# Rotary sums, half swaps and bf16 splitting as identity matmuls in PSUM, in a two-layer cross-attention kernel

**Trace summary.** The page is one execution under the profiler, slowest core; times in us unless marked ns, Lnnn a source line. Parts: engine busy times, 40 slices in busy tenths (PEclk is TensorE's granted clock), DMA queues, the critical chain, the costliest instruction groups (busy, mean ns, idle before and its releaser), DMA issues.

```text
span 217.9 us, 3688 instructions; the slowest of 8 cores (213.0 to 217.9 us)
## 1 busy us (share of the span) xinstructions
PE 178.1 (82%) x1392; PEld 117.1 (54%) x1392; DVE 115.5 (53%) x300; ACT 77.7 (36%) x161; POOL 25.8 (12%) x29
## 2 busy tenths in 40 slices
PE   2766986877899989988696888788988688986993
PEld 1233554441344556467484633677867575355882
DVE  1877999989958987204383841070015194260001
ACT  2065022300235566772500066463341006753220
POOL 8910364000050000000000000000100000005000
PEclk9979999997559999999999799999999999996999
DMA  5980285740075200980013000008710400000001
GB/s 116 266 266 3 67 236 131 192 100 1 0 185 143 96 0 5 267 247 12 3 36 109 1 5 0 3 0 240 243 43 21 130 1 5 0 3 0 0 0 48
DMA packets 12281, 17.56 MB, mean 81 GB/s; under 512 B 1740, under 2 KB 7656, under 8 KB 12136
## 3 DMA queue, kind: packets, MB, share of 16 engines
q1 hardware_dynamic: 9416, 10.35, 17.4%
q10 hardware_dynamic: 2848, 6.97, 11.1%
HBM read 10.51 MB, written 0.26 MB: 49 GB/s over the span
## 4 chain that ended last, share of the span: by engine, by line
PE 52%; DVE 23%; issue 9%; DMA 6%; SPq 5%; ACT 2%; ACTq 0%; DVEq 0%
PE ps_o L638 10%; PE ps_work L653 7%; PE ps_exp L665 6%; PE ps_exp L602 6%; DVE swap L726 5%; SPq L393 4%; PE ps_work L559 4%; PE ps_work L443 3%; PE ps_work L494 3%; DMA KA<-part 2%; PE ps_work L645 2%; DVE rot L730 2%; DVE ps_work L792 2%; DMA xkey<-in_xk 2%; PE ps_work L474 2%
## 5 line engine op out<-in xcount | busy, mean ns | idle before, releaser
L941 ACT ACTIVATE probs<-ps_exp 128x512 f32<-128x512 f32 (+4 forms) x72 | 34.3, 501 | 71.4 <-PE ps_exp L610 49.1
L443 PE MATMUL ps_work<-ones 128*128 128x256 bf16 x274 | 37.5, 277 | 0.9 <-DVE mcol L792 0.8
L443 PEld LDWEIGHTS ps_work<-ones 128*128 128x128 bf16 x274 | 26.2, 99 | 6.7 <-DVE mcol L792 2.4
L792 DVE CUSTOM_DVE_ANT_0 ps_work<-ps_work,mask_wide 128x512 f32<-128x512 f32 x32 | 21.7, 708 | 3.0 <-PE ps_work L559 2.7
L559 PE MATMUL ps_work<-KA,Q_sa 96*128 96x512 bf16 x48 | 21.2, 451 | 1.2 <-DMA KA<-part 1.0
L653 PE MATMUL ps_work<-hT_ln,w_up 128*128 128x256 f32 x64 | 17.7, 409 | 2.4 <-issue 2.4
L844 DVE TENSOR_TENSOR x<-x,ps_exp 128x512 f32<-128x512 f32 x2 | 1.4, 686 | 33.0 <-PE ps_exp L665 33.0
L811 DVE TENSOR_REDUCE mcol<-ps_work 128x2 f32<-128x308 f32 (+2 forms) x32 | 13.1, 463 | 9.3 <-PE ps_work L566 4.7
L602 PE MATMUL ps_exp<-Q_sa,KA 98*128 98x256 bf16 (+7 forms) x128 | 17.0, 241 | 0.0
L665 PE MATMUL ps_exp<-w_down,hid 128*128 128x256 f32 x64 | 16.1, 379 | 0.0
L653 PEld LDWEIGHTS ps_work<-hT_ln,w_up 128*128 128x128 f32 x64 | 13.1, 207 | 4.8 <-issue 2.8
(11 more groups left out here) (130 smaller groups left out, 257.2 us busy)
## 6 DMA issues: line engine op xcount, KB each, us to landing
KA<-part SPq DMA_DIRECT2D x12, 256.0 KB, 3.9
Q_sa<-part SPq DMA_DIRECT2D x12, 128.0 KB, 2.7
w_up<-in_fc ACTq DMA_DIRECT2D x2, 512.0 KB, 5.7
w_down<-in_fc ACTq DMA_DIRECT2D x2, 512.0 KB, 9.7
w_down<-in_l1w ACTq DMA_DIRECT2D x2, 512.0 KB, 6.5
w_up<-in_l1w ACTq DMA_DIRECT2D x1, 1024.0 KB, 6.2
KC<-part SPq DMA_DIRECT2D x12, 80.0 KB, 6.4
Q_ca<-part SPq DMA_DIRECT2D x6, 128.0 KB, 2.4
```

The source lines that it names most:

```text
L443: pe.matmul(dst[:, 0:HALF], ones3[:, :], ones3[:, :].unsqueeze(1).to_broadcast([P, HALF // P, P]), start=True, stop=True)
L792: ins = dve.tensor_tensor_reduce(src[:, :], src[:, :], mask_wide[:, :], 1.0, NEG, ALU.add, ALU.max, dst)
L941: act.activation(dst, src, ACT.Exp, scale=SCALE).then_inc(free(s), 1)
```

**Old kernel.**

| | before |
|---|---|
| time, median of 2 runs | 219.5 us (219.36 to 219.65) |
| profiled execution, its own time | 219.72 us |
| profiled execution, span of the slowest core (cores 213.0 to 217.9) | 217.9 us |
| TensorE matmul busy | 178.1 us (82%), 1392 |
| TensorE weight load busy | 117.1 us (54%) |
| VectorE busy | 115.5 us (53%), 300 |
| ScalarE busy | 77.7 us (36%), 161 |
| GpSimd busy | 25.8 us (12%), 29 |
| chain that ended last | PE 52%, DVE 23%, issue 9%, DMA 6%, SP queue 5%, ACT 2% |

**Reference program.**

```python
def L0(x, y):                        # x (2, 1024, 256), y (2, 154, 256); 16 heads of 16
    h = ln(x, ln1);  q = (h @ sa_wq + sa_bq) * 16 ** -0.5;  k = h @ sa_wk + sa_bk;  v = h @ sa_wv + sa_bv
    x = x + attn(rope(q), rope(k), v, causal=True) @ sa_wo + sa_bo
    h = ln(x, ln2);  q = (h @ ca_wq + ca_bq) * 16 ** -0.5;  k = y @ ca_wk + ca_bk;  v = y @ ca_wv + ca_bv
    x = x + attn(rope(q), rope(k), v, causal=False) @ ca_wo + ca_bo
    return x + gelu_tanh(ln(x, ln3) @ fc1_w + fc1_b) @ fc2_w + fc2_b
def rope(u):                         # halves u1, u2 of each head; c, s by position
    return concat([u1 * c - u2 * s, u2 * c + u1 * s])
def L1(q, y):
    Q, K, V = q @ Wq.T + bq, y @ Wk.T + bk, y @ Wv.T + bv
    h = ln(attn(Q, K, V, causal=True) + q, ln4)
    return gelu(h @ W1.T + b1) @ W2.T + b2 + h
out = L1(L0(x, ctx_1024), ctx_1024)
```

**Patch.** The two products with cosine and sine are still VectorE's, now as plain multiplies over all 128 partitions. Their sum and the swap of halves are made in PSUM by two float32 matmuls, one with the identity and one with a rotated identity (`sum`). The bf16 parts are copied from that bank, and each part is taken off in the bank by a bf16 matmul with minus the identity (`cut`), the copies on ScalarE or, as `CUT_ON_DVE` lists, on VectorE. Biases of queries and keys become a matmul into the projection's bank. The step list is reordered, `stats ln1 1` among it, the first DMA is that of the bias rows, and GpSimd's constants are set up in one stretch at the start. The counts in `WARM_WAIT` are as before.

```diff
+CUT_ON_DVE = (("k", 0, 1), ("k", 1, 1), ("sa", 0, 1), ("ctxk", 0, 0), ("ctxk", 0, 1), ("ctxk", 0, 2),
+              ("ctxk", 1, 0), ("ctxk", 1, 1), ("ctxk", 1, 2))
+def pieces(unit):
+    return [(f,) for f in range(KT)] if unit[0] == "k" else [tuple(range(KT))]
+def rotary(unit):
+    return unit[0] != "la" and unit != ("ctxk", 1)
+def ring_of(s):
+    return "exp" if s[0] == "proj" and not rotary(s[1]) else RING_OF[s[0]]      # and "sum": "exp"
+def split(unit, j=0):
+    return [("sum", unit, j)] * rotary(unit) + [("cut", unit, j, 1), ("cut", unit, j, 2)]
...
-    keys = ([("table", ACT.Sqrt, 0), ("stats", "ln1", 0), ("warm", WARM_START), ("tr", "ln1", 0), ("tr", "ln1", 1),
-             ("stats", "ln1", 1)] + k[0] + [("tr", "ln1", 2), ("tr", "ln1", 3)]
-            + second(("k", 0)) + q["sa"] + second(("sa", 0)) + k[1]
-            + [("v", 0)] + second(("k", 1)) + [("v", 1), ("v", 2), ("v", 3), ("table", ACT.Exp, 0)])
+    keys = [("table", ACT.Sqrt, 0), ("stats", "ln1", 0), ("warm", WARM_START), ("tr", "ln1", 0), ("tr", "ln1", 1),
+            ("proj", k0, 0), ("proj", k0, 1), ("stats", "ln1", 1), ("sum", k0, 0), ("tr", "ln1", 2), ("cut", k0, 0, 1), ("sum", k0, 1), ("tr", "ln1", 3),
+            ("cut", k0, 0, 2), ("cut", k0, 1, 1), ("proj", q, 0), ("cut", k0, 1, 2), ("place", k0), ("proj", k1, 0), ("sum", q, 0), ("proj", k1, 1),
+            ("cut", q, 0, 1), ("sum", k1, 0), ("cut", q, 0, 2), ("place", q), ("v", 0), ("cut", k1, 0, 1), ("sum", k1, 1), ("cut", k1, 0, 2), ("cut", k1, 1, 1),
+            ("v", 1), ("cut", k1, 1, 2), ("place", k1), ("v", 2), ("v", 3), ("table", ACT.Exp, 0)]
...
-    out += [("ctxv", 0), ("tr", "ln2", 0)] + q["ca"]
-    out += second(("ca", 0)) + attention("ca", CROSS_LAG)
+    out += [("ctxv", 0), ("tr", "ln2", 0), ("proj", ("ca", 0), 0)] + split(("ca", 0)) + [("place", ("ca", 0))]
+    out += attention("ca", CROSS_LAG)
...
# TensorE, proj: after the projection's matmuls, with start=False
+                    for fi, f in enumerate(pieces(unit)[j]):
+                        row = bias3[:, BIAS_ROWS.index(wn.replace("_w", "_b")), f * P:(f + 1) * P]
...
+                        mm = pe.matmul(dst[:, fi, :], row, ones, start=False, stop=True, skip_group_check=True)
+                elif k == "sum":
...
+                    pe.matmul(dst[:, 0:cols], idf, turns[:, n % 2, 0, 0:cols], start=True, stop=False, skip_group_check=True)
+                    ready(s, pe.matmul(dst[:, 0:cols], idswap, turns[:, n % 2, 1, 0:cols], start=False, stop=True, skip_group_check=True))
+                elif k == "cut":
...
+                    pe.wait_ge(s_part[unit][i - 1], j + 1)
+                    pe.matmul(piece_of(bank(accumulated(unit, j)), unit, j), idneg[:, :], part_of(unit_nth[unit], i - 1, w)[:, fs[0]:fs[0] + len(fs), :],
+                              start=False, stop=True, skip_group_check=True).then_inc(s_less, 1)
# VectorE
-                        dve.scalar_tensor_tensor(shaped(r), shaped(src[:, 0:w]), c0(bias, f), angle(cosT, 0, P), ALU.add, ALU.mult)
-                        for lo, hi in ((0, 64), (64, 0)):
-                            ins = dve.scalar_tensor_tensor(shaped(swap[lo:lo + 64, f, 0:w]), shaped(src[hi:hi + 64, 0:w]),
-                                                           c0(bias, f, hi, hi + 64), angle(sinT, hi, hi + 64), ALU.add, ALU.mult)
...
-                            link(dve.tensor_tensor(r, r, v, ALU.add))
-                elif k == "first":
...
+                    for i, table in enumerate((cosT, sinT)):
+                        dst = turns[:, n % 2, i, 0:m * w].rearrange("p (f n) -> p f n", n=w)
...
+                            ins = dve.tensor_tensor(dst, src, table[:, t0:t0 + w].unsqueeze(1).to_broadcast([P, m, w]), ALU.mult)
...
# the copies, on ScalarE (or VectorE where CUT_ON_DVE says so)
+                if (k == "sum" or k == "proj" and not rotary(s[1])) and s[1] + (0,) not in CUT_ON_DVE:
+                    after_ready(act, s)
+                    cut_to(act, copied, s[1], s[2], 0)
+                if k == "cut" and s[1] + (s[3],) not in CUT_ON_DVE:
+                    act.wait_ge(s_less, nth[s] + 1)
+                    cut_to(act, copied, *s[1:])
```

More of the change, by code:

```diff
@@ L170, in order @@
 def order():
[L171 to L176, removed]
-    keys = ([("table", ACT.Sqrt, 0), ("stats", "ln1", 0), ("warm", WARM_START), ("tr", "ln1", 0), ("tr", "ln1", 1),
-             ("stats", "ln1", 1)] + k[0] + [("tr", "ln1", 2), ("tr", "ln1", 3)]
-            + second(("k", 0)) + q["sa"] + second(("sa", 0)) + k[1]
-            + [("v", 0)] + second(("k", 1)) + [("v", 1), ("v", 2), ("v", 3), ("table", ACT.Exp, 0)])
+    k0, k1, q = ("k", 0), ("k", 1), ("sa", 0)
@@ new lines, in order @@
+    cx = [("ctxk", l) for l in range(2)]
+    keys = [("table", ACT.Sqrt, 0), ("stats", "ln1", 0), ("warm", WARM_START), ("tr", "ln1", 0), ("tr", "ln1", 1),
[3 more added lines that the diff above has]
+            ("v", 1), ("cut", k1, 1, 2), ("place", k1), ("v", 2), ("v", 3), ("table", ACT.Exp, 0)]
@@ L181, in order @@
     out = keys + attention("sa", SA_LAG, [[("load", n)] for n in SA_LOADS],
-                           [[t] for t in cx[0] + second(("ctxk", 0))] + [[("load", n)] for n in TAIL_LOADS])
+                           [[t] for t in [("proj", cx[0], 0)] + split(cx[0]) + [("place", cx[0])]] + [[("load", n)] for n in TAIL_LOADS])
     out += [("table", ACT.Sqrt, 1), ("tr", "oT_sa", 0), ("wo", "sa"), ("stats", "ln2", 0), ("table", ACT.Exp, 1)]
-    out += [("ctxv", 0), ("tr", "ln2", 0)] + q["ca"]
-    out += second(("ca", 0)) + attention("ca", CROSS_LAG)
+    out += [("ctxv", 0), ("tr", "ln2", 0), ("proj", ("ca", 0), 0)] + split(("ca", 0)) + [("place", ("ca", 0))]
@@ L186, in order @@
+    out += attention("ca", CROSS_LAG)
     out += [("table", ACT.Sqrt, 2), ("tr", "oT_ca", 0), ("wo", "ca"), ("stats", "ln3", 0), ("table", ACT.Gelu_apprx_tanh, 0)]
-    out += cx[1][:-1] + [("ctxv", 1), ("tr", "ln3", 0)] + [("load", n) for n in MLP_LOADS]
-    out += mlp(0)[:6] + cx[1][-1:] + second(("ctxk", 1)) + [("load", "up1")] + mlp(0)[6:] + [("table", ACT.Exp, 2)]
-    out += [("tr", "x3", 0)] + q["la"] + second(("la", 0)) + attention("la", CROSS_LAG)
+    out += [("proj", cx[1], 0)] + [("ctxv", 1), ("tr", "ln3", 0)] + [("load", n) for n in MLP_LOADS]
@@ L190, in order @@
+    out += mlp(0)[:6] + split(cx[1]) + [("place", cx[1])] + [("load", "up1")] + mlp(0)[6:] + [("table", ACT.Exp, 2)]
+    out += [("tr", "x3", 0), ("proj", ("la", 0), 0)] + split(("la", 0)) + [("place", ("la", 0))] + attention("la", CROSS_LAG)
     out += [("table", ACT.Sqrt, 3), ("addatt",), ("stats", "ln4", 0), ("table", ACT.Gelu, 0), ("tr", "ln4", 0)]
@@ L207, in build @@
         if s[0] in RING_OF and not (s[0] == "down" and s[2]) and s[:2] != ("warm", 0):
-            r = RING_OF[s[0]]
+            r = ring_of(s)
             use[s] = used[r] = used.get(r, -1) + 1
-    units_of = [s[1] for s in ORDER if s[0] == "first"]
+    units_of = [s[1] for s in ORDER if s[0] == "place"]
     unit_nth = {s: i for i, s in enumerate(units_of)}
-    rotated = [s for s in units_of if s != ("sa", 0)]
+    turned = [s for s in ORDER if s[0] == "proj" and rotary(s[1])]
     items = {s[1:]: i for i, s in enumerate(s for s in ORDER if s[0] == "row")}
@@ L298, in build @@
         s_xn = sem("xn_ready")
-        s_part = {s: [sem("part%d_" % i + "_".join(map(str, s))) for i in range(3)] for s in units_of}
-        s_rot = {s: sem("first_part_off_" + "_".join(map(str, s))) for s in units_of}
+        s_part = {s: [sem("part%d_" % i + "_".join(map(str, s))) for i in range(2)] for s in units_of}
+        s_less = sem("part_taken_off")
         s_put = {s: sem("placed_" + "_".join(map(str, s))) for s in units_of}
@@ L345, in part_of, with accumulated, piece_of, cut_to @@
             return part[:, n % 2, i, 0:KT * w].rearrange("p (f n) -> p f n", f=KT)
[L347 to L351, removed]
+        def accumulated(unit, j):
+            return ("sum" if rotary(unit) else "proj", unit, j)
+        def piece_of(a, unit, j):
+            w, fs = width_of(unit), pieces(unit)[j]
+            return a[:, 0:len(fs) * w].rearrange("p (f n) -> p f n", n=w)
+        def cut_to(eng, op, unit, j, i):
+            n, w, fs = unit_nth[unit], width_of(unit), pieces(unit)[j]
+            if n >= 2:
+                eng.wait_ge(s_put[units_of[n - 2]], 16 * NPROD)
+            ins = op(part_of(n, i, w)[:, fs[0]:fs[0] + len(fs), :], piece_of(bank(accumulated(unit, j)), unit, j))
+            ins.then_inc(free(accumulated(unit, j)) if i == 2 else s_part[unit][i], 1)
         pv_of = {s[1:]: nth[s] for s in ORDER if s[0] == "pv"}
@@ L360, in _ @@
             half = CH // P // 2
+            sp.dma_start(brow[:, :], rows).then_inc(s_rows, 16)
             sp.dma_start(xkey[:, 0:half, :], tiles(xk)[:, 0:half, :]).then_inc(s_xkey[0], 16)
-            sp.dma_start(idf[:, :], ident).then_inc(s_ident, 16)
+            sp.dma_start(idw[:, :], ident).then_inc(s_ident, 16)
```

(95 more changed lines are left out.)

103 lines of the change are left out of this document (36 added, 67 removed).

**Predicted.** The prediction took VectorE at the start and the queries' splitting and placing before cross-attention as bounds, with TensorE's added work lengthening both: 219.5 + 11.5 + 4.4 + 2 - 1 gives 236.5 us, range 228 to 244.

**After the run.** New time over old: 1.210, so slower.

The changed kernel takes 264.1 us (median of 11 runs), the kernel before 218.8: ratio 1.210, 95% interval 1.203 to 1.216. That is 45.2 us more, and outside the range of 228 to 244.

A forecast was written before the change was run, and what follows sets the result against it.

The forecast's parts named there:

- VectorE's work leaves a path on which TensorE's takes its place: Start, before self-attention: over half of VectorE's rotary work goes, TensorE's list becomes 32 us; first maxima at 53, plus 11.5 us.
- TensorE's own work: Start: a 32 us list on TensorE from 14.5 us, reaching the first maxima at 46.5 at best, against 41.4.
- copies between cuts: Start, on TensorE: waiting for copies between the cuts adds about 3 us ahead of the first maxima.
- The late statistics: Start: second half's statistics behind the first keys' products; normalised rows at about 27 instead of 17.4, TensorE idles some 4 us.
- GpSimd's constants: Start of the kernel: the prediction gives their setup no term and lets TensorE's list begin at 14.5 us.
- Fillers behind the cuts: Before cross-attention: the 70 fillers, started at 108.4 before, come behind the cuts and last until 122: plus 4.4 us.
- Second layer and context keys: Second layer and context keys: about 2 us more of matmuls and waits.
- what was to be absorbed: About 1 us of the added time, taken off the total.
- The sum of 236.5: Whole kernel: 219.5 + 11.5 + 4.4 + 2 - 1 gives 236.5 us; slower by over 2% given 0.90.

**Why the prediction was right in its direction and wrong in its size.**

The main cause of the 45 us is in two parts. About 20 us is TensorE's clock: the granted clock fell to 0.81 of full speed at 42.5 us and stayed there for 160 us. With TensorE's idle stretch near 26 to 30 us filled by 36 constant matmuls, two of five executions had no core fall and took 243.8 and 245.2 us, beside 264.2 for the changed kernel on the same chip; with the step of the statistics moved ahead, which removes the stretch, no core fell and the kernel took 242.1. The other 24.5 us are a longer path without that fall, read on a core that did not fall against a core of the kernel before with the same mean clock, so good to a few microseconds: 18.5 of them are there by self-attention's first maximum (the start of its row maxima on VectorE), 1.4 more by the queries' projection of cross-attention, 4.1 in the wait ahead of its first maximum and 0.5 behind it.

- **VectorE's work leaves a path on which TensorE's takes its place: right.** VectorE fell from 115.5 to 95.4 us busy and the kernel became slower; TensorE, on the core without the fall, rose from 178.1 to 197.4. The forecast of 1.8 us for a float32 sum of 512 columns was met (two matmuls 0.86 us apart, 1.7 us in all at full clock). The ten sum matmuls of the start hold TensorE for 12 us, half-clock stretch included, where 9 were reckoned. With the statistics and the memset of the next two points ahead again, the first maximum came at 49.7 us, where the forecast's terms without the late statistics (46.5 for TensorE's own work, and 3 for copies between cuts) give 49.5.
- **The late statistics: the mechanism right, the cost too small.** The change moves the second half's statistics behind the products of the first keys. Forecast was some 4 us of idle TensorE; it was 3.9. What the forecast missed is what comes behind the stretch: half clock, 1.2 GHz, from some 29 to 36 us, by which a sum took 3.4 instead of 1.7 us. With the statistics ahead the first maximum came 6.9 us sooner (53.0 instead of 59.9): 4.1 of the later start, 2.8 of the half clock. The forecast had the first maxima at 53, though its own terms (46.5, 4 and 3) add up to 53.5.
- **GpSimd's constants: overlooked.** The forecast priced their move at nothing. The 6.9 us memset, moved from 2.2 to 6.4 us, lay across VectorE's first reciprocal and its neighbour, which took over 4 us instead of about 1; the first projection started 3.7 us later, of which the forecast had 0.4. With the memset alone put back the reciprocal took 0.7 us and the kernel 261.1. In all three kernels the reciprocal ended 0.03 us behind the memset (9.11, 9.74 and 13.31 us).
- **Fillers behind the cuts: right.** The 70 constant matmuls ahead of cross-attention's scores now start behind the cuts and end after the placing. Forecast plus 4.4 us, measured plus 4.1.
- **Second layer and context keys: right but for what was to be absorbed.** Forecast 2 us less 1; the two stretches that hold them grew by 1.9, less than two cores of one kernel differ by.
- **The sum of 236.5: wrong by a term that was not in it.** Every duration was taken from rows at full clock. The path alone would have been 219.5 + 24.5 = 244.0, at the upper end of the range, 7.5 us over the forecast, of which the memset makes 3.3 and the half-clock stretch 2.8. The step that failed most is the unsaid one, that the clock would stay as it was: it cost another 20 us.

Why the clock falls is settled only in part. Float32 density alone is not it: the kernel before with ten dead float32 identity matmuls added ran TensorE without a gap for 22 us at clock 1.00 and took 223.0 us; bf16 sums in the changed kernel left the low level in place at 261.5. In this order of steps the idle stretch makes the fall far more frequent, as filling it shows (36 of 40 cores low without the fillers, 6 of 40 with them), and as the earlier statistics show (none of 32, on a chip where the kernels with the memset ahead and with bf16 sums had 32 of 40 and 32 of 32 low). But an artificial idle stretch of 5.1 us in the order with early statistics brought the low level to 6 of 48 cores only, on another chip, so the stretch is not sufficient. It is not necessary either: one pair of cores fell in three of five filled executions, and on that other chip the kernel before, whose longest wait of TensorE in the first 60 us of its trace is 1.8 us, had 28 of 56 cores low. What it acts together with, perhaps the load with which all cores start again, was not isolated.

On the memset, the Trainium skill says in "SBUF — State Buffer", section "SBUF: two separate sides", that VectorE in a two-port mode and GpSimd share an exclusive lock, and that the second to come is held for the other's whole instruction. By that rule the trace agrees: VectorE's instructions began inside the memset and ended 0.03 us behind it. No run here shows in which mode they ran, nor whether the reciprocal was held itself or only by the instruction ahead of it on VectorE.

What the mended kernel says of the change itself: with the statistics and the memset ahead and fewer fillers it still takes 235.2 us against 219.1. Before, from 24 to 46 us VectorE was busy 21.5 of 22 us and TensorE 17.9, so TensorE had only 4 us of room there for 9 us of sums.

**What to carry to other kernels.**

Work moved from an engine that bounds a stage to one that is nearly as full there has to be summed on the receiver first, in its own durations: here a sum by two float32 identity matmuls cost 1.7 us for 512 columns, and with three side effects of the change mended the kernel was still 16 us slower. When a step list is shared by all engines, moving one step (the statistics) or one constant's setup (the memset) moves it on every engine; and filler matmuls have to stand where the wait is now, not where it was. Look at the granted clock of all cores before reading any path: a reorder of the same instructions was worth 22 us here, most of it clock.

**What the runs showed of the hardware.**

- A granted TensorE clock of 0.81 from 42.5 to about 203 us, on most cores of the changed kernel (90 of 112, and 36 of 40 on a chip where it was run again), entered some 7 us after the clock came back from 0.5 behind a 4 us idle stretch. With the memset ahead, all six cores that fell in the profiled execution did so between 38 and 39.5 us, 6 to 8 us after they had come back. In the kernel before with dead work, 22 us of gapless float32 and bf16 matmuls stayed at 1.00.
- Pairs of cores fall together: in three executions of the kernel with the idle stretch filled, cores 4 and 5 alone were at 0.83 to 0.86, and in one of the changed kernel cores 0 and 1 were at 0.84 while cores 2 and 3 stayed at 0.94. The chips differ: on one, the unchanged kernel before had 28 of 56 cores at this level and took 229.5 us instead of 219.
- A GpSimd memset of 2 partitions by 8192 words (6.92 us) stretched a VectorE tensor-scalar instruction and the reciprocal behind it, on 128 x 4 float32, from 0.2 to over 4 us each, until it ended, while the batch statistics ahead of them, inside the memset too, ran at their usual 1.4 us for four.
